# Token sums from a column of ones in the Gram products, and attention weights turned by the DMA queue

## What was changed

**Token sums.** Each row of `hlA` is made two elements longer: 514 in place of 512 float16 elements. Element 512 holds 1.0 in the high part and 0.0 in the low part; GpSimd writes them once, after the weights that are staged in the same place have been used. The Gram products m = 1, 2, 3 read one element further, so that their last output column holds the token sums of block m (385, 257 and 129 columns). Block 0 keeps 8 matmuls of one column behind product 3. VectorE reads each block's sum on its own, ahead of the Gram sum of the same product: four instructions of one column in place of one of four columns.

**Attention weights.** The 64 transposes on TensorE and the eight copies on ScalarE and VectorE go. SyncE turns each block with one DMA transpose (`turn_U`) straight to U, in tiles 2 and 3 behind `turn_g` of steps 4, 6, 8 and 10. ScalarE waits for the landing before it writes a slot of `ut` again, TensorE before it reads U in tile 5.

**Places.** As `hlA` is 32 bytes longer in all, each region behind it in `scratch`, and each tensor behind `scratch`, starts 32 bytes later.

```diff
-        scratch = sb("scratch", [P, 14848])
+        scratch = sb("scratch", [P, 14856])
...
-        hlA = region(2048, 2048, F16).rearrange("p (h s d) -> p h s d", h=2, s=SUB)
-        hlQ = region(4096, 2048, F16).rearrange("p (s h d) -> p h s d", h=2, s=SUB)
+        hlA = region(2048, 2056, F16).rearrange("p (h s d) -> p h s d", h=2, s=SUB)
+        hlQ = region(4104, 2048, F16).rearrange("p (s h d) -> p h s d", h=2, s=SUB)
...
-        GP = region(9728, 2048, F16).rearrange("p (r k) -> p r k", r=P_RING)
-        GT = region(11776, 3072, F16).rearrange("p (r k t) -> p r k t", r=T_RING, k=8)
+        GP = region(9736, 2048, F16).rearrange("p (r k) -> p r k", r=P_RING)
+        GT = region(11784, 3072, F16).rearrange("p (r k t) -> p r k t", r=T_RING, k=8)
...
+            def turn_U(i):
+                sp.wait_ge(u_lo, i + 1)
+                sp.dma_start(U[:, i // 4, :, :, (i % 4) * P:(i % 4 + 1) * P].rearrange("p h c t -> p (h c) t"),
+                             ut_rows[:, i % 4, :], transpose=True).then_inc(U_landed[i % 4], 16)
...
                     turn_g(STEPS * n + s)
+                    if n in (2, 3) and s in (4, 6, 8, 10):
+                        turn_U(4 * (n - 2) + (s - 4) // 2)
...
+            pool.wait_ge(tern_p, 4)
+            nc.gpsimd.memset(hlA[:, 0, :, D:D + 2], 1.0).then_inc(one_set, 1)
+            nc.gpsimd.memset(hlA[:, 1, :, D:D + 2], 0.0).then_inc(one_set, 1)
...
                 if m == 0:
+                    pe.wait_ge(one_set, 2)
                     pe.wait_ge(ln_lo["A"], SUB * n)
...
-                w = D - m * P
+                w = D - m * P + (m > 0)
...
-                                                hlA[:, r, s, m * P:D],
+                                                hlA[:, r, s, m * P:m * P + w],
...
                 if m == DC - 1:
-                    for c in range(DC):
-                        for s in range(SUB):
-                            for h in range(2):
-                                last = nc.tensor.matmul(g[:, 256 + c:257 + c], hlA[:, h, s, c * P:(c + 1) * P],
-                                                        ones16[:, 0:1], start=(s == 0 and h == 0),
-                                                        stop=(s == SUB - 1 and h == 1))
+                    for s in range(SUB):
+                        for h in range(2):
+                            last = nc.tensor.matmul(g[:, w:w + 1], hlA[:, h, s, 0:P], ones16[:, 0:1],
+                                                    start=(s == 0 and h == 0), stop=(s == SUB - 1 and h == 1))
...
                 if r == 7:
                     pe.wait_ge(gt_saved, 2 * (o + 1))
                     pe.wait_ge(mu_split, 2 * (o + 1))
+                    wait_turned(pe, U_landed, 2)
...
-            def scaled(n, b):
...
-                        for h in range(2):
-                            for c in range(DC):
-                                last = nc.tensor.transpose(ps[:, h, c, :], ut[:, i % 4, h, c * P:(c + 1) * P],
-                                                           id16[:])
-                        last.then_inc(u_ready, 1)
...
-                        wait(act, u_ready, i - 3)
+                        wait(act, U_landed[i % 4], 16 * (i // 4))
...
+                means = () if m == 0 else ((m, w),) if m < DC - 1 else ((m, w), (0, w + 1))
...
-                        V.scalar_tensor_tensor(mu[:], mean, TS / XS, mu[:], ALU.mult, ALU.add).then_inc(mu_saved, 1)
+                    for c, at in means:
+                        V.scalar_tensor_tensor(mu[:, c:c + 1], S[m % 2][:, at:at + 1], TS / XS, mu[:, c:c + 1],
+                                               ALU.mult, ALU.add).then_inc(mu_saved, 1)
...
-                    V.tensor_copy(U[:, i // 4, :, :, (i % 4) * P:(i % 4 + 1) * P],
-                                  S[1][:].bitcast(F16).rearrange("p (h c t) -> p h c t", h=2, c=DC)
-                                  ).then_inc(u_saved[1], 1)
```

More of the change, by code:

```diff
@@ L106, in macaron_kernel @@
         hl_rows = region(0, 2048, F16).rearrange("p (s k) -> p s k", s=SUB)
-        hlA = region(2048, 2048, F16).rearrange("p (h s d) -> p h s d", h=2, s=SUB)
-        hlQ = region(4096, 2048, F16).rearrange("p (s h d) -> p h s d", h=2, s=SUB)
[L109 to L112, removed]
-        GP = region(9728, 2048, F16).rearrange("p (r k) -> p r k", r=P_RING)
-        GT = region(11776, 3072, F16).rearrange("p (r k t) -> p r k t", r=T_RING, k=8)
+        hlA = region(2048, 2056, F16).rearrange("p (h s d) -> p h s d", h=2, s=SUB)
+        hlQ = region(4104, 2048, F16).rearrange("p (s h d) -> p h s d", h=2, s=SUB)
+        hlQ_rows = region(4104, 2048, F16).rearrange("p (s k) -> p s k", s=SUB)
+        vb = region(6152, 1024).rearrange("p (r t) -> p r t", r=2)
+        ub = region(7176, 1024).rearrange("p (r t) -> p r t", r=2)
+        gf = region(8200, 1536).rearrange("p (r f) -> p r f", r=G_RING)
+        GP = region(9736, 2048, F16).rearrange("p (r k) -> p r k", r=P_RING)
+        GT = region(11784, 3072, F16).rearrange("p (r k t) -> p r k t", r=T_RING, k=8)
         q_tmp = muT[:].rearrange("p (r d) -> p r d", r=2)
-        GH = [region(a, 2048, F16).rearrange("p (h c d) -> p h c d", h=2, c=DC) for a in (4096, 2048)]
+        GH = [region(a, 2048, F16).rearrange("p (h c d) -> p h c d", h=2, c=DC) for a in (4104, 2048)]
         QW = [[ub[:, 0, :], ub[:, 1, :]], [Gacc[:, 0, :], Gacc[:, 1, :]]]
@@ L125, in macaron_kernel @@
         WT_st = X[:, 6 * SUB:8 * SUB, :]
-        ut = region(4096, 2048, F16).rearrange("p (r h d) -> p r h d", r=4, h=2)
+        ut = region(4104, 2048, F16).rearrange("p (r h d) -> p r h d", r=4, h=2)
+        ut_rows = region(4104, 2048, F16).rearrange("p (r k) -> p r k", r=4)
         def small(name, *shape):
@@ L189, in macaron_kernel @@
         tsum_ready, tsum_saved = sem("tsum_ready"), sem("tsum_saved")
-        u_chain, u_scale, u_hi, u_lo, u_ready = (
-            sem(n) for n in ("u_chain", "u_scale", "u_hi", "u_lo", "u_transposed"))
-        u_saved = [sem("u_saved0"), sem("u_saved1")]
+        u_chain, u_scale, u_hi, u_lo = (sem(n) for n in ("u_chain", "u_scale", "u_hi", "u_lo"))
+        U_landed = [sem(f"U_landed{r}") for r in range(4)]
         ln_stat, ln_aggr, ln_pre, ln_pow, ln_r, ln_v, ln_hi, ln_lo = (
@@ L213, in macaron_kernel @@
         gram_ready, gram_saved = sem("gram_ready"), sem("gram_saved")
-        mu_saved = sem("mu_saved")
+        mu_saved, one_set = sem("mu_saved"), sem("one_column_set")
         q_ready, q_mul, q_add, q_saved = (
@@ L473, in tile @@
                     if with_gram and s >= 13:
-                        if hooks and s == 13:
-                            pe.wait_ge(u_saved[0], 2 * (n - 1))
-                            pe.wait_ge(u_saved[1], 2 * (n - 1))
                         gram(n, s - 13, with_q)
@@ L589, in first @@
                     last.then_inc(tsum_ready, 1)
-            def scaled(n, b):
[L593 to L601, removed]
-                        for h in range(2):
-                            for c in range(DC):
-                                last = nc.tensor.transpose(ps[:, h, c, :], ut[:, i % 4, h, c * P:(c + 1) * P],
-                                                           id16[:])
-                        last.then_inc(u_ready, 1)
             tile(0, False, False, first)
[L609 to L612, removed]
+            for n in range(1, 2 * NT):
                 tile(n, n <= NT, NT - 1 <= n < 2 * NT - 1, drain=n == 2 * NT - 1)
@@ L650, in ln_high @@
                 act.wait_ge(ln_v[kind], SUB * k + s + 1)
-                nc.scalar.activation(dst[:, 0, s, :], buf[:, s % 2, :], ACT.Copy).then_inc(ln_hi[kind], 1)
+                nc.scalar.activation(dst[:, 0, s, 0:D], buf[:, s % 2, :], ACT.Copy).then_inc(ln_hi[kind], 1)
             def gelu(n, s):
@@ L848, in ln_low @@
                 dve.wait_ge(ln_v[kind], SUB * k + s + 1)
-                V.tensor_tensor(dst[:, 1, s, :], buf[:, s % 2, :], dst[:, 0, s, :], ALU.subtract
+                V.tensor_tensor(dst[:, 1, s, 0:D], buf[:, s % 2, :], dst[:, 0, s, 0:D], ALU.subtract
                                 ).then_inc(ln_lo[kind], 1)
@@ L911, in gram_add @@
                 w = D - m * P
-                mean, part = S[m % 2][:, 256:256 + DC], S[m % 2][:, 0:w]
+                part = S[m % 2][:, 0:w]
+                means = () if m == 0 else ((m, w),) if m < DC - 1 else ((m, w), (0, w + 1))
                 if (n - 1) % TPB == 0:
-                    if m == DC - 1:
-                        V.tensor_scalar(mu[:], mean, TS / XS, None, ALU.mult).then_inc(mu_saved, 1)
+                    for c, at in means:
+                        V.tensor_scalar(mu[:, c:c + 1], S[m % 2][:, at:at + 1], TS / XS, None, ALU.mult
+                                        ).then_inc(mu_saved, 1)
                     V.tensor_scalar(Gacc[:, m, m * P:D], part, GS / XS / XS, None, ALU.mult).then_inc(gram_saved, 1)
                 else:
-                    if m == DC - 1:
```

(6 more changed lines are left out.)

9 lines of the change are left out of this document (removed).

## The computation

```python
def bitlinear(x, w):                       # w becomes {-1, 0, 1} * gamma
    xn = layer_norm(x)
    x_hat = absmax_quant(xn)
    return einsum('bsd,od->bso', x_hat, ternarize(w))

def ffn(x, w_fc, w_proj):                  # 512 -> 2048 -> 512
    return bitlinear(gelu(bitlinear(x, w_fc)), w_proj)

def attn(x, W, b):
    q, k, v = split(x @ W + b, 3)
    qn = q / norm(q, axis=tokens)
    kn = k / norm(k, axis=tokens)
    return qn * sum(kn * v, axis=tokens)

x = x + 0.5 * ffn(layernorm(x), w_fc, w_proj)
x = x + attn(layernorm(x), W, b)
x = x + 0.5 * ffn(layernorm(x), w_fc, w_proj)
```

## Where the time went without the edit

| | |
|---|---|
| median of 3 runs | 1109.86 us (1109.23 to 1109.9) |
| the profiled execution, its own time | 1110.0 us |
| its span, from the first to the last instruction | 1108.2 us |
| PE busy | 1085.2 us, 98% of the span |
| ACT busy | 709.3 us, 64% |
| DVE busy | 658.4 us, 59% |
| POOL busy | 86.7 us, 8% |
| DMA, mean | 114 GB/s |
| TensorE's granted clock, mean | 1.000 of full speed |

### One profiled run, no edit

The page is one execution under the profiler, slowest core; times in us unless marked ns, Lnnn a source line. Parts: engine busy times, 40 slices in busy tenths (PEclk is TensorE's granted clock), DMA queues, the critical chain, the costliest instruction groups (busy, mean ns, idle before and its releaser), DMA issues.

```text
span 1108.2 us, 16984 instructions
## 1 busy us (share of the span) xinstructions
PE 1085.2 (98%) x5700; PEld 518.4 (47%) x5700; DVE 658.4 (59%) x1527; ACT 709.3 (64%) x1580; POOL 86.7 (8%) x127
## 2 busy tenths in 40 slices
PE   3999999999999999999999999999999999999998
PEld 1444454545454555454544544454444444444443
DVE  7956676465555655756667556647656555554534
ACT  6766767686676644775666754745848466474764
POOL 0001101010002111000000021100000000000000
PEclk9999999999999999999999999999999999999999
DMA  9565753645455365364445554743747465463744
GB/s 340 115 114 124 176 101 77 124 91 101 92 108 122 87 132 109 67 121 92 95 84 94 100 121 88 170 105 79 133 90 139 94 130 109 96 133 67 134 95 96
DMA packets 381511, 125.93 MB, mean 114 GB/s; under 512 B 370416, under 2 KB 370416, under 8 KB 380912
## 3 DMA queue, kind: packets, MB, share of 16 engines
q1 hardware_dynamic: 375360, 109.10, 49.9%
q0 software_dynamic: 4512, 15.73, 4.8%
q10 hardware_dynamic: 1552, 0.01, 0.1%
HBM read 25.17 MB, written 8.39 MB: 30 GB/s over the span
## 4 chain that ended last, share of the span: by engine, by line
PE 95%; ACT 2%; DMA 1%; issue 1%; DVE 0%; SPq 0%; POOL 0%; ACTq 0%; DVEq 0%
PE A L416 39%; PE H L400 39%; PE S L455 7%; PE S L432 5%; PE SQ L531 2%; ACT qT L730 1%; PE SQ L543 1%; PE SQ L416 1%; PE S L439 1%; PE SQ L539 0%; DMA X<-x 0%; ACT scratch L645 0%; PE S L604 0%; ACT scratch L659 0%; PE S L587 0%
## 5 line engine op out<-in xcount | busy, mean ns | idle before, releaser
L400 PE MATMUL H<-wf,xT 128*128 128x512 fp8e4 x2048 | 486.5, 380 | 2.8 <-DVE wf L1132 1.6
L416 PE MATMUL A<-wp,scratch 128*128 128x512 fp8e4 x2016 | 475.6, 379 | 0.0
L856 DVE SCALAR_TENSOR_TENSOR scratch<-scratch,kap 128x512 f16<-128x512 f32 x256 | 191.9, 751 | 329.3 <-ACT scratch L667 328.5
L659 ACT ACTIVATE scratch<-H,hscale 128x512 f32<-128x512 f32 x256 | 175.1, 684 | 324.7 <-PE H L400 324.0
L400 PEld LDWEIGHTS H<-wf,xT 128*128 128x128 f16 x2048 | 198.7, 98 | 240.7 <-DVE wf L1132 3.5
L416 PEld LDWEIGHTS A<-wp,scratch 128*128 128x128 f16 x2016 | 197.3, 98 | 237.8
L667 ACT ACTIVATE scratch<-scratch,kap 128x512 f16<-128x512 f32 x256 | 183.3, 716 | 4.5
L674 ACT ACTIVATE dump<-scratch 128x512 f32<-128x512 f32 x256 | 157.4, 615 | 0.0
L849 DVE TENSOR_TENSOR scratch<-scratch 128x512 f16<-128x512 f32 x128 | 87.2, 684 | 1.6 <-ACT scratch L651 1.6
L455 PE MATMUL S<-U,qT 128*128 128x512 f16 x384 | 88.1, 379 | 0.0
L645 ACT ACTIVATE scratch<-X,nbF,rf 128x512 f32<-128x512 f32 x64 | 51.5, 805 | 50.1 <-DVE nbF L843 30.7
(11 more groups left out here) (171 smaller groups left out, 562.0 us busy)
## 6 DMA issues: line engine op xcount, KB each, us to landing
out<-X SPq DMA_DIRECT2D x32, 256.0 KB, 2.5
X<-x POOLq DMA_DIRECT2D x14, 512.0 KB, 4.4
X<-wfT SPq DMA_DIRECT2D x4, 1024.0 KB, 10.7
scratch<-scratch SPq DMA_TRANSPOSE x256, 3.1
scratch<-WT POOLq DMA_DIRECT2D x12, 256.0 KB, 2.9
Gacc<-WT POOLq DMA_DIRECT2D x12, 256.0 KB, 3.1
X<-wpT SPq DMA_DIRECT2D x2, 1024.0 KB, 16.5
scratch<-wpT SPq DMA_DIRECT2D x2, 1024.0 KB, 16.2
```

The source lines that it names most:

```text
L400: last = nc.tensor.matmul(H[s % 2][:], xT[:, n % 2, DC * h + c, i * P:(i + 1) * P], wf[:, c, j * D:(j + 1) * D], start=(c == 0 and h == 0) ...
L416: last = nc.tensor.matmul(A_of(u)[:], GT[:, Q % T_RING, 4 * h + f, :], wp[:, 4 * j + f, :], start=(j == 0 and f == 0 and h == 0), stop=(j ...
L659: nc.scalar.activation(gf[:, Q % G_RING, :], H[s % 2][:], ACT.Gelu, scale=hscale[:, 0:1], accum_out=g_sum[:, n % 2, i, j:j + 1]).then_inc( ...
L856: V.scalar_tensor_tensor(g[:, D:2 * D], gf[:, Q % G_RING, :], kap[:, 0:1], g[:, 0:D], ALU.mult, ALU.subtract).then_inc(lo_done, 1)
```

## On the chip

Change in run time: -0.72%.

The changed kernel takes 1101.76 us, the median of 6 runs (1100.8 to 1102.45), against 1109.73 us before (6 runs, 1109.23 to 1109.9): a ratio of 0.9928, 95% interval 0.9915 to 0.994. The forecast was 1101.9. In a later comparison the same kernel had the ratio 0.9925 (0.9913 to 0.9938).

What follows compares the result with a forecast made beforehand. TensorE, busy 98% of the span, was taken as the bound. From 1110.0 us, -4.68 + 0.12 - 3.56 + 0.08 + 0.1 = -7.94 us gave 1102.1 profiled, 1101.9 median; range 1100.9 to 1104.6 (8 in 10).

Steps and rivals of the forecast that it cites:

- Part 1: TensorE, Gram products: 24 of 32 one-column matmuls go in each of 8 tiles, at 24.4 ns each, saving 4.68 us.
- Part 2: TensorE: 36 matmuls a tile get one more column, costing 0.12 us; high end 15.4 us if charged as the next shape.
- Part 3: TensorE, tiles 2 and 3: removing 64 transposes of attention weights at 55.6 ns each saves 3.56 us.
- Part 4: Other engines: removed copies gain nothing; an extra small VectorE instruction delays the Gram sum after tile 6, +0.08 us once.
- Part 5: SyncE: eight added DMA transposes, about 1.29 us of issue each, block nothing and make TensorE wait nowhere.
- Part 6: Sources and a target of DMA transposes start 32 bytes later: no change in landing taken, bounds -0.1 to +1.3 us.
- the chain in tile 7: After tile 6, four turn_q lead to ScalarE waiting for qT, then TensorE idle 0.36 us; forecast to grow by 0.1 us.
- A: Rival: part of the gain returns as a wait or dearer small matmuls, singly 1102.4 to 1103.9 us; chance 0.13.
- two together 1104.5: The forecast time if two of the rival's three causes (0.6, 1.3 and 2.0 us) came true at once.
- the 0.6 and the 2.0 us: Two possible costs: tile 6's 0.6 us returning in full as a wait; eight small matmuls at 55.6 ns, +2.0 us.
- B: Rival: Gram products slow from rows 1028 bytes apart or odd widths, giving 1114.7 or 1117.2 us; chance 0.08.
- C: Rival: shifted buffers slow every DMA transpose, only the qT chain pays; 1103.2 us with +1.3 us on landing; chance 0.05.

Runs made afterwards that it cites:

- e6_pitch_even: Changed kernel with rows of hlA 1088 bytes apart instead of 1028 and even widths 386, 258 and 130: 1101.59 us, ratio 0.9928 to the kernel before.
- e1_turn_only: Kernel before with only the attention-weights half: blocks of U turned by DMA, Gram products, one-column matmuls and places unchanged; 1107.25 us, ratio 0.9978.
- e5_turn_gram: Changed kernel with one sum instruction for product 3 and the Gram blocks' 24 TensorE transposes replaced by 12 DMA transposes: 1100.15 us, ratio 0.9915.
- e3_shift_only: Kernel before with only the places moved: scratch 32 bytes longer, every region from hlQ on 32 bytes later; 1109.69 us, ratio 1.0001.
- the halves: Two runs, each the kernel before plus one half: attention weights turned by DMA, 1107.25 us; column of ones with the 32-byte shift, 1105.57 us.
- e7_aligned: Changed kernel with 96 unused bytes ahead of scratch, so hlQ, GP and GT start on a multiple of 256 bytes: 1101.17 us, ratio 0.9925.

## Afterwards

### Why the prediction was right

**Part 1, sums of one column:** right. Forecast 4.68 us; 0.78 to 0.18 us in 8 tiles is 4.8. The eight that stay are 22 ns each by their piece of the chain, where 24.4 was assumed; in both kernels the `fc` behind the small ones has 1.75 us in place of 1.73, and with these 0.02 us both prices come to 25 ns.

**Part 2, wider products:** right in the choice between 0.12 and 15.4 us. The pieces grew by 0.03 us a tile, 0.24 in all at the precision of the rows. e6_pitch_even shows that neither shape nor place matters.

**Part 3, transposes:** right. The price was the distance of 55.6 ns, not the duration of 219 ns. Nor was it the 275 ns of the Trainium skill (TensorE: Matmul & The Clock Gate, "Part 4: PE-mode transpose"), which no run here agrees with. The run e1_turn_only, its wait put back, gives 3.64 us for 64, 3.56 within the rounding of two spans, and 24 others in e5_turn_gram give the same price again.

**Part 4, VectorE:** right, +0.06 us for a forecast of +0.08.

**Part 5, SyncE:** right, though one of its reasons was misread: it says that TensorE does not wait in tile 7, and the 0.4 us wait of the earlier trace rows is in tile 7, on the way from the first four transposes to qT. The eight transposes landed in 3.2 us at the median, and there is no wait for U:

```profile
U<-scratch SPq DMA_TRANSPOSE x8, 3.2
```

**Part 6 and the chain in tile 7:** the place was right, the sign was not. I had the wait grow by 0.1 us, and it fell by 0.15, which is hardly more than the 0.13 by which e3_shift_only, without any change of instructions, is under the kernel before. That a shift of 0.1 us between TensorE and the chain decides it is therefore not shown. The landing of qT, for which I took no change, is what moves the wait: the runs without extra transfers in tile 7 have it between nothing and 1.51 us. That the sum came within 0.2 us was luck in this term: in the changed kernel's two traces the burst to qT did not stall. Had it done so as in the halves, I estimate 1103 (1101.8 and the 1.3 us between waits of 0.21 and 1.51), still inside the range.

**Rivals:** A came true in the halves only. Its "two together 1104.5" holds for the 0.6 and the 2.0 us; the 1.3 and the 2.0 would have made 1105.2, outside the range. B and C were refuted by e6_pitch_even and e3_shift_only. What I wrote ahead of e7_aligned, that the landing is fixed cost, was wrong in general and right for the step of 32 bytes.

### What to carry to other kernels

On an engine that is busy for 98% of the time, price what is removed by the distance from start to start in the chain, not by the duration of one: 24 ns against 163, 56 against 219. Compare variants by the part of the span behind a fixed early point, since the start alone moved by up to 1.25 us between executions, a sixth of this gain. And look for the one place where a burst of transfers is waited for in full: it took up to 1.15 us from what a half of this change was worth alone.

### What the runs showed of the hardware that was not expected

- DMA transposes whose source starts on a multiple of 256 bytes land in 2.7 to 2.8 us in place of 3.1 to 3.2 and take 44.4% of the engines in place of 49.9% (kernel before, aligned and not). At 128, 160 and 224 bytes past one it makes no difference how far past.
- Bursts of DMA transposes stall now and then: in tile 7 of three executions a microsecond has 38, 55 or 132 packets in place of some 770. Of 234 stalls in the fourteen traces 175 have a packet of an instruction queue in the microsecond before, where 5 to 21 would by chance. The cause is open.
- After 3.75 us without a matmul the granted clock of two stretches of 4 us was 0.72 and 0.85 on average, a part of them at the lower level (1.2 GHz) in place of 2.4, and a group of eight matmuls took 2.5 to 2.7 us in place of 1.73. After waits of 1.51 us and less (e1_turn_only) it stayed at 1.00.
- Matmuls of 385, 257 and 129 columns, from rows 1028 bytes apart, take the same time as those of 386, 258 and 130 from rows 1088 bytes apart (1.96 us for 12, 2.00 us for 24).
